# An adaLN block with a gated scan and a ternary FFN: the order of mixer end, FFN1(0) and FFN2 of tiles 0 and 1 changed, and two LN1 operations of tiles 2 and 3 on GpSimd

### What is the reference?

```python
def bitlinear(x, W, b):                # ternary weights, 8-bit activations per token
    w_scale = clip(mean(abs(W)), EPS)
    Wq = clip(round(W / w_scale), -1, 1) * w_scale
    x_scale = clip(max(abs(x), axis=-1), EPS)
    xq = clip(round(x * (127 / x_scale)), -128, 127) * (x_scale / 127)
    return xq @ Wq.T + b
...
# x: (8, 2048, 1024); W_f, W_i, W_h: (1024, 1024); W1: (4096, 1024); W2: (1024, 4096)
mod = (silu(c) @ wmod).reshape(8, 6, 1, -1)
sa, ca, ga, sb, cb, gb = (mod[:, i] for i in range(6))
ga, gb = sign_floor(ga), sign_floor(gb)      # sign * max(abs, 0.25)
h = layernorm(x) * (1 + ca) + sa             # LN1
f_pre, i_pre, h_pre = h @ W_f.T + b_f, h @ W_i.T + b_i, h @ W_h.T + b_h
# log_f, log_i from softplus of f_pre, i_pre; log_g(h_pre); a scan over the 2,048 tokens
x = x + ga * exp(log_h)
h = layernorm(x) * (1 + cb) + sb             # LN2
x = x + gb * bitlinear(gelu(bitlinear(h, W1, b1)), W2, b2)
```

### What does the change do?

It takes the three W1 items of half 1 into the middle of half 2, behind two columns of the modulation; makes the mean and 1/std of tile 1 earlier; and orders the end of the mixer, FFN1(0), FFN1(1) and FFN2 of tiles 0 and 1 anew: where the statistics, norm, maximum, transposes and scales of LN2 of tiles 1, 2 and 3 stand, which engine makes the affine of LN2 of tile 1 (ScalarE instead of VectorE), in what pieces the last scans and residual sums are made, and where modulation columns 40 to 47 are loaded and made. Buffers move to suit. And GpSimd makes LN1's subtraction of the mean and product with 1/std of tiles 2 and 3, four operations of 128 x 2048 a tile, while VectorE goes on with the gating, and then VectorE makes the affine.

```diff
-ABS_PLAN = {1: "aaa", 2: "ddmmaammmm", 3: "maaamaaaaa", 4: "ddmmaammmm", 5: "maaamaaaa",
+ABS_PLAN = {1: "", 2: "ddmmaaaaammmm", 3: "maaamaaaaa", 4: "ddmmaammmm", 5: "maaamaaaa",
             6: "ddaaaa"}
-ABS_MID = {2: 2, 3: 3, 4: 2, 5: 3, 6: 4}
-ABS_END = {1: 3, 3: 5, 5: 4}
+ABS_MID = {2: 5, 3: 3, 4: 2, 5: 3, 6: 4}
+ABS_END = {3: 5, 5: 4}
 ABS_KIND = "".join(c for h in range(1, 7) for c in ABS_PLAN[h] if c != "m")
...
     jobs += [("keep", 1, i) for i in range(KEPT)]
-    jobs += [("tern", 1, 7)] + [("mod", 40 + i) for i in range(4)]
-    jobs += [("tern", 1, 8 + i) for i in range(8)]
-    jobs += [("mod", 44 + i) for i in range(4)]
+    jobs += [("tern", 1, 7 + i) for i in range(9)]
+    jobs += [("mod", 40 + i) for i in range(8)]
     jobs += [("tern", 1, i) for i in range(16, 32)]
     return jobs
...
         for e in range(3):
             E.dma_start(out=mw(e), in_=wmx[e]).then_inc(sMW[e], 16)
-        E.wait_ge(sPr[11], 16)
+        E.wait_ge(sPr[14], 16)
         E.dma_start(out=mw(3), in_=wmx[3]).then_inc(sMW[3], 16)
-        E.wait_ge(sPr[14], 16)
+        ring_wait(E, job_index("mod", 15))
...
-        E.wait_ge(sMix, 3 * 10)
+        E.wait_ge(sMix, 3 * 14)
         E.dma_start(out=wide(xt(3), KC), in_=wide(xL[3], KC)).then_inc(sX[3], 16)
         def tern_round(m, i):
...
             E.wait_ge(sTq, 32 + 4 * (d + 1))
             E.dma_start(out=w2qd[d], in_=W2S[d % 4]).then_inc(sWs[d % 4], 16)
+        def norm(n):
+            E.wait_ge(sMix, 24 * (n - 1))
+            E.wait_ge(sRs, n + 1)
+            for half in range(2):
+                c = wide(ch(HS[n % 2], 4 * half, 4), 4)
+                E.tensor_tensor(c, wide(xt(n, 4 * half, 4), 4), rep(MB, 4),
+                                ALU.subtract).then_inc(sNp, 1)
+                E.wait_ge(sNp, 3 * n - 5 + 2 * half)
+                E.tensor_tensor(c, c, rep(RB, 4),
+                                ALU.mult).then_inc(sNa if half else sNp, 1)
+
+        norm(2)
+        norm(3)
         for i in range(32):
             tern_round(0, i)
...
             if q == 24:
                 E.wait_ge(sX2, 8)
                 stats(4, xt(0))
+            if q == 28:
+                E.wait_ge(sX2, 16)
+                stats(5, xt(1))
             if q == 30:
                 abs_sum(0)
                 max_transposes(0)
         scale_bcast(0)
         for p in range(NP):
             ffn1_pair(0, p)
-            if p == 1:
-                E.wait_ge(sBv, 1)
-                E.wait_ge(sX2, 16)
-                stats(5, xt(1))
-            if p == 7:
-                E.wait_ge(sMn, 6)
-                E.wait_ge(sVr, 6)
+            if p == 10:
                 max_transposes(1)
-            if p == 10:
+            if p == 12:
                 scale_bcast(1)
         for p in range(NP):
...
                 stats(6, xt(2))
-            if n == 8:
+            if n == 10:
                 E.wait_ge(sMn, 7)
                 E.wait_ge(sVr, 7)
                 max_transposes(4)
-            if n == 9:
+            if n == 11:
                 scale_bcast(4)
-            if n == 10:
+            if n == 12:
                 E.wait_ge(sBv, 5)
                 E.wait_ge(sX2, 32)
                 stats(7, xt(3))
         for p in range(NP):
             ffn1_pair(2, p)
-            if p == 0:
+            if p == 1:
                 E.wait_ge(sMn, 8)
                 E.wait_ge(sVr, 8)
...
                 hc = 2 * p + c
                 E.activation(ch(H1[t % 2], hc), ch(ET[g % 2], c), AF.Gelu,
                              bias=B1V[:, hc:hc + 1]).then_inc(sGe, 1)
+
+        def h2_affine(n):
+            E.wait_ge(sNa, n + 1)
+            for k in range(KC):
+                c = ch(HS[(n % 4) % 2], k)
+                E.activation(c, c, AF.Identity, scale=CB1[:, k:k + 1],
+                             bias=slot(3)[:, k:k + 1]).then_inc(sH2, 1)
         def abs_sums(first, count):
...
                     E.wait_ge(sX[1], 16)
                     squares(1, 0, xt(1, 0, 4))
                     squares(1, 1, xt(1, 4, 4))
+                    mean(1)
+                    rstd(1)
                 if t in (1, 2) and s == 0 and i in (0, 2):
...
                         E.wait_ge(sX2, 8)
                     squares(4, i // 2, xt(0, 2 * i, 4))
+                if i == 3 and h == 6:
+                    E.wait_ge(sX2, 16)
+                    squares(5, 0, xt(1, 0, 4))
+                    squares(5, 1, xt(1, 4, 4))
+                if h == 7 and i == 0:
+                    mean(5)
+                if h == 7 and i == 1:
+                    rstd(5)
                 if i == 1 and h < 7:
-                    if h == 1:
-                        mean(1)
...
-        squares(5, 0, xt(1, 0, 4))
-        squares(5, 1, xt(1, 4, 4))
+        gate_sig(7)
         tern_sign(0, 4)
         tern_sign(0, 5)
-        gate_sig(7)
-        mean(5)
-        for n in range(6, 9):
-            tern_sign(0, n)
-        rstd(5)
         for p in range(NP):
             gelu_pair(0, p)
-            for n in range(9 + 3 * p, min(12 + 3 * p, 32)):
+            for n in range(6 + 3 * p, min(9 + 3 * p, 32)):
                 tern_sign(0, n)
+            if p == 5:
+                h2_affine(5)
             if p >= 10:
                 abs_item(1, KEPT + 2 * (p - 10))
                 abs_item(1, KEPT + 2 * (p - 10) + 1)
-            if p == 10:
+            if p == 12:
                 scale_evac(1, BS1[1], B127X)
         for p in range(NP):
             gelu_pair(1, p)
             if p < 10:
                 if p == 6:
-                    E.wait_ge(sX2, 32)
+                    E.wait_ge(sSc, 8)
                 abs_item(1, (KEPT + 12 + 2 * p) % 32)
                 abs_item(1, (KEPT + 13 + 2 * p) % 32)
...
                 tern_sign(1, 2 * (p - 13))
                 tern_sign(1, 2 * (p - 13) + 1)
-        for n in range(6, 10):
+        for n in range(6, 16):
             tern_sign(1, n)
         scale_evac(3, BS2[1], B127[:])
-        for n in range(10, 16):
-            tern_sign(1, n)
         E.wait_ge(sX2, 24)
-        E.wait_ge(sTq, 42)
+        E.wait_ge(sTq, 46)
         squares(6, 0, xt(2, 0, 4))
         squares(6, 1, xt(2, 4, 4))
...
                 magnitude(tmp, ch(buf, k, 2))
                 settle()
                 small(E.tensor_tensor(LMX[:], LMX[:], tmp, ALU.max))
+                if n == 4 and k == 4:
+                    var(5)
         def x_quant(t, c):
...
                 norm_mul(n, half, half == 1)
                 if half == 0:
                     settle()
+                else:
+                    E.wait_ge(sNa, n + 1)
+                for k in range(4 * half, 4 * half + 4):
+                    affine(n, k, CA1, slot(0), sHh)
+
+        def ln1_affine(n):
+            for half in range(2):
+                if half == 0:
+                    E.wait_ge(sNp, 3 * n - 4)
                 else:
                     E.wait_ge(sNa, n + 1)
...
         for h in range(1, 2 * T):
             t, s = h // 2, h % 2
-            gate_sub(h - 1)
+            if h < 7:
+                gate_sub(h - 1)
             if h == 1:
                 gate_v(0)
+                var(1)
                 gate_scan(0)
-                var(1)
-                for j in range(16, 18):
-                    mod_col(j)
                 ln1_norm(1)
-                for j in range(18, 24):
+                for j in range(16, 24):
                     mod_col(j)
                 E.wait_ge(sMod, 24)
                 sign_floor(GAN, slot(2), -1.0)
...
                     var(t + 1)
                     plan(h, 0, 1)
-                    ln1_norm(t + 1)
                 else:
                     plan(h, 0, 4)
                 gate_v(h - 1)
+                if s == 1:
+                    ln1_affine(t + 1)
                 if s == 0:
-                    plan(h, 4, 8)
+                    plan(h, 4, len(ABS_PLAN[h]) - 2)
                 gate_scan(h - 1)
                 gate_x2(h - 1)
-                plan(h, 1 if s == 1 else 8, 99)
+                plan(h, 1 if s == 1 else len(ABS_PLAN[h]) - 2, 99)
                 if h == 5:
                     E.wait_ge(sMod, 40)
                     small(E.tensor_scalar(CB1[:], slot(4), 1.0, None, ALU.add))
...
             else:
                 w_scale(0)
                 scales(0, 0)
+                gate_sub(6)
+                x_quant(0, 0)
                 gate_sub(7)
-                x_quant(0, 0)
+                h2_norm(5, 0, to_act=True)
                 gate_v(6)
-                E.tensor_copy(CBG, CBC).then_inc(sCb, 1)
-        gate_scan(6)
-        E.wait_ge(sSc, 7)
-        settle()
-        var(5)
+                settle()
         for p in range(NP):
             ffn1_step(0, p)
             if p == 1:
+                gate_scan(6, 0, 2)
+            if p == 2:
+                gate_scan(6, 2, 4)
+                E.wait_ge(sSc, 7)
+                E.tensor_copy(CBG, CBC).then_inc(sCb, 1)
+            if p == 3:
```

(111 more changed lines are left out.)

1 line of the change is left out of this document (removed).

### Where does the old version spend its time?

How to read it: one execution, slowest core, us unless ns; L and a number is a source line. 1 busy time by engine, 2 the same in 40 slices (tenths; PEclk the granted TensorE clock), 3 DMA queues, 4 the chain that set the end, 5 groups by cost and what they waited for, 6 DMA issues and landing times.

```text
span 812.8 us, 9539 instructions; the slowest of 8 cores (804.2 to 812.8 us)
## 1 busy us (share of the span) xinstructions
PE 683.3 (84%) x3004; PEld 298.0 (37%) x3004; DVE 577.0 (71%) x762; ACT 391.4 (48%) x516; POOL 114.5 (14%) x90
## 2 busy tenths in 40 slices
PE   0459797998888675688998799499999999899997
PEld 0124243433333232233443244144444444344443
DVE  1571988889889799997899886736676789682222
ACT  2207757897995896559965534220243334000000
POOL 1010000000000599100015554300000000000000
PEclk9799999999998897799999899799999999999999
DMA  8999899648333629338918959401200000113111
GB/s 173 243 265 167 236 263 318 198 129 291 105 130 129 211 82 320 103 114 258 287 52 269 293 183 281 154 26 40 79 1 0 1 1 1 65 40 117 65 39 40
DMA packets 33457, 117.11 MB, mean 144 GB/s; under 512 B 3840, under 2 KB 3968, under 8 KB 32896
## 3 DMA queue, kind: packets, MB, share of 16 engines
q1 hardware_dynamic: 30240, 101.73, 39.1%
q0 software_dynamic: 2880, 14.68, 9.2%
q10 hardware_dynamic: 288, 0.10, 0.1%
HBM read 114.40 MB, written 12.58 MB: 156 GB/s over the span
## 4 chain that ended last, share of the span: by engine, by line
PE 37%; DVE 28%; DMA 12%; issue 9%; ACT 8%; SPq 4%; DVEq 1%; POOL 0%; ACTq 0%; POOLq 0%
PE PS L579 17%; PE PS L597 17%; SPq L407 4%; DMA R<-wmx 3%; DMA W1Q<-w1T 3%; DVE R L1064 3%; DVE R L987 3%; DMA R<-wmodC 2%; DVE HS L948 2%; DVE R L1122 2%; DMA W1Q<-wmodC 2%; DVE R L1066 2%; DMA out_img<-R 2%; DVE R L1080 1%; DVE RG L921 1%
## 5 line engine op out<-in xcount | busy, mean ns | idle before, releaser
L579 PE MATMUL PS<-HS,W1Q 128*128 128x512 bf16 x1024 | 232.1, 389 | 18.2 <-DVE R L1109 10.9
L597 PE MATMUL PS<-R 128*128 128x512 bf16 x1024 | 229.1, 386 | 5.3 <-ACT R L760 4.7
L528 PE MATMUL PS<-HS,R 128*128 128x512 bf16 x704 | 163.9, 392 | 22.3 <-ACT R L717 14.7
L579 PEld LDWEIGHTS PS<-HS,W1Q 128*128 128x128 fp8e4 x1024 | 101.6, 100 | 147.3 <-issue 34.9
L597 PEld LDWEIGHTS PS<-R 128*128 128x128 fp8e4 x1024 | 101.3, 99 | 132.0 <-issue 16.6
L778 ACT ACTIVATE R<-R,CPF 128x512 bf16<-128x512 f32 x128 | 85.2, 713 | 103.0 <-DVE R L1109 102.8
L528 PEld LDWEIGHTS PS<-HS,R 128*128 128x128 bf16 x704 | 70.0, 100 | 114.9 <-issue 40.9
L456 POOL TENSOR_SCALAR RG<-RG,WSI 128x1024 f32<-128x1024 f32 x39 | 57.5, 1482 | 281.0 <-DVE WSI L1026 244.5
L1153 DVE SCALAR_TENSOR_TENSOR R<-PS,GBW,SX 128x512 f32<-128x512 f32 x32 | 24.0, 749 | 96.5 <-PE PS L597 86.8
L1109 DVE TENSOR_TENSOR R<-PS,BS1a 128x1024 f32<-128x1024 f32 x32 | 38.9, 1219 | 17.4 <-PE PS L579 17.4
L1109 DVE TENSOR_TENSOR R<-PS,SX 128x1024 f32<-128x1024 f32 x32 | 39.0, 1220 | 13.1 <-PE PS L579 13.1
(11 more groups left out here) (132 smaller groups left out, 691.0 us busy)
## 6 DMA issues: line engine op xcount, KB each, us to landing
RG<-w2T SPq DMA_DIRECT2D x48, 512.0 KB, 6.0
RG<-w1T SPq DMA_DIRECT2D x33, 512.0 KB, 6.3
RG<-wmodC SPq DMA_DIRECT2D x20, 512.0 KB, 8.6
W1Q<-wmodC SPq DMA_DIRECT2D x17, 512.0 KB, 13.4
R<-w1T SPq DMA_DIRECT2D x16, 512.0 KB, 6.8
out_img<-R SPq DMA_DIRECT2D x32, 256.0 KB, 2.5
W1Q<-w1T SPq DMA_DIRECT2D x15, 512.0 KB, 13.5
R<-wmx POOLq DMA_DIRECT2D x8, 768.0 KB, 23.4
```

Source lines behind the costliest of these rows:

```text
L528: i = E.matmul(b[:, :], mw(e)[:, gi * 1024 + k * 128:gi * 1024 + (k + 1) * 128], ch(HS[t % 2], k), start=(k == 0), stop=(k == KC - 1))
L579: i = E.matmul(PS[bank + c][:, :], W1Q[:, hc * 1024 + k * 128:hc * 1024 + (k + 1) * 128], ch(HS[t % 2], k), start=(k == 0), stop=(k == KC ...
L597: i = E.matmul(ffn2_bank(n)[:, :], W2S[d % 4][:, kc * 128:(kc + 1) * 128], ch(H1[t % 2], kc), start=(kc == 0), stop=(kc == HC - 1))
```

### How fast was the old version?

| what | value |
|---|---|
| time, median of 3 runs | 819.74 us (818.46 to 820.06) |
| the profiled execution | 814.32 us, span of its slowest core 812.8 us |
| PE busy | 683.3 us (84%) |
| DVE busy | 577.0 us (71%) |
| ACT busy | 391.4 us (48%) |
| POOL busy | 114.5 us (14%) |
| chain that ended last | PE 37%, DVE 28%, DMA 12%, issue 9%, ACT 8% |
| HBM read, written | 114.40 MB, 12.58 MB |

### What did the forecast say?

Outside the matmuls it took the kernel to be bound by VectorE and what VectorE waits for. Gains of 4 + 15 + 10 + 3 less 5 gave 27 us off 819.7: 793 us, in 8 of 10 cases 779 to 807.

### What happened to the run time?

Change in run time: +2.3%.

The changed kernel takes 837.65 us in the median (834.52 to 838.38, 4 runs), the kernel before 819.1 us beside it; the ratio is 1.023 (95% interval 1.0201 to 1.0258). The prediction was 793 us, faster. In some executions, whatever the kernel, the cores of one die take some 45 us longer at a lower granted clock; the ratios and intervals here leave them out, and none of the changed kernel's was one. The profiled execution took 837.4 us.

A forecast was written before the change was run, and what follows sets the result against it.

The forecast's parts named there:

- the first affine come about 10 us after 1/std: Mixer, tiles 2 and 3: VectorE waits for the sigmoids, so its first affine comes about 10 us after 1/std, the last 12 to 17.
- TensorE's slack of some 10 us a tile: Mixer: TensorE has some 10 us a tile of slack while LN1 is made, but tile 3 becomes nearly bound by it.
- 5 us on GpSimd's work for both tiles: Mixer, LN1 of tiles 2 and 3: cost of GpSimd's four operations a tile, about 12 us, perhaps 16; 5 us lost.
- The adverse case: GpSimd over 5 us an operation, slowing VectorE: tiles 2 and 3 lose 15 us each, FFN1(0) gains nothing; 824 us; slower: 0.07.
- The gain of the reorder: Gains forecast for moved sums, FFN1(0), FFN2's later transposes and moved mod columns: 4, 15, 10 and 3 us.
- The three absolute sums moved a half later, 4 us: ScalarE's sums behind half 1 move one half later, behind VectorE's items, against TensorE's 5.14 us stop: about 4 us gained.
- The start of FFN1(0) and its length, 15 us: Tile 0's scales no longer queue behind gate subtractions; tile 1's LN2 moves, removing a 10.86 us stop: 15 us gained.
- ScalarE hold the stage: FFN1(0): after the gain, ScalarE's signs, Gelus, sigmoids and sums, an estimated 85 of the stage's 93 us, limit it.
- FFN2's later transposes, 10 us: FFN2 of tiles 0 and 1: tile 2's transposes come two groups later, over the 10.60 us stop: 10 us gained.
- the modulation columns behind the scales, 3 us: Four mod columns move behind the scales of tile 1: about 3 us gained.

### Why was the prediction wrong?

**The main cause.** GpSimd's LN1 of tiles 2 and 3 makes the kernel slower, by 20 us: with LN1 put back on VectorE and the rest of the change left in, it took 817.31 us, 20.3 us less than the changed kernel's 837.65; put alone into the kernel before, it cost 21.7 us. The reorder is worth nothing in sum (0.9979 of before, interval 0.9955 to 1.0003).

**The mechanism.** Two things add up, and both come of GpSimd. First, the two engines take turns, instruction by instruction: beside GpSimd's operations of 4.07 us, gating operations of VectorE of 2.29 us took 5.45 and 5.96 us, and GpSimd's third and fourth took 6.11 and 5.93. Second, GpSimd is slow: its four operations are 16.3 us a tile undisturbed, VectorE's own four 4.9. So the first affine, which TensorE waits for, reached it 20.7 us after 1/std (at 172.29 us; the norm began at 151.59) and the scan began after 22.7 us instead of 12.7. TensorE's stops ahead of tiles 2 and 3 grew to 15.8 and 17.5 us, 27.6 us more in sum; some 7 us of other stops in the mixer went, and FFN1(0) began 20.5 us later than with LN1 on VectorE.

Either of the two is enough by itself. With GpSimd making the same arithmetic into a buffer that nobody reads, and VectorE making the norm itself, the kernel took 840.18 us, as slow as with the real work moved: taking turns alone costs that. With the affine ahead of the gating it took 834.29 us: there the gating kept its 2.3 us an operation, and waiting for GpSimd's result still left 17.0 us of the loss. In the changed kernel, by an estimate from its rows, they share it: undisturbed, GpSimd's fourth operation would end 16.5 us after 1/std and let TensorE run from some 16 us after 1/std instead of 20.7, so of the 10 us a tile taking turns is 4 to 5 and GpSimd's latency the rest. No run tried that split.

The Trainium skill says of such pairs, in SBUF — State Buffer, section Who interferes with whom, that a VectorE instruction with two SBUF inputs, or one in a two-port mode, and a GpSimd instruction that reads SBUF take a shared port as an exclusive lock for the whole instruction. The gating operations (two SBUF inputs) agree with it. The affines, with one input, were drawn out too: four went from 1.38 to 8.83 us beside the shadow work, which fits a two-port mode; no run shows in which mode they ran.

**The step that failed.** The prediction had the first affine come about 10 us after 1/std and the last after 12 to 17, let TensorE's slack of some 10 us a tile absorb most of it, and put 5 us on GpSimd's work for both tiles. Its start was right: the gating began 5.0 us after 1/std, as it said, and GpSimd's own time was 16.3 us for its 12 to 16. What it left out is that the engines exclude each other. The two gating operations took 11.4 us instead of 4.6 and the first affine 4.2 instead of 0.40, so the first affine was done after 20.6 us and the last after 22.8. The slack was about as large as it said: at 1/std TensorE still had 5.0 us of work, and later stops of 4.3 us in tile 2 went. But by the same rows a last affine after 16 to 17 us would already cost some 5 us in each tile, not 5 for both. The cost measured was 20.3 us. The warning stood in the trace of before, where four scans that take 4.8 us elsewhere took 8.0 while GpSimd was rounding (from its chain of work that ended last):

```profile
283.60 8.04 DVE R L987 x4
```

The adverse case that it named, GpSimd needing over 5 us an operation and slowing VectorE for a loss of 15 us a tile, had the direction and the mechanism, but an operation of 4.07 us was enough, and it was given 7 in 100. Its price of 824 us does not follow from its terms either: 819.7 + 30 with 17 us of gains left is 833 us.

**The gain of the reorder, 32 us in the sum, was nil.** That is the second step that failed, and the larger one in the sum. Term by term, in the kernel with the reorder alone:

- *The three absolute sums moved a half later, 4 us.* The stop of 5.14 us that ScalarE's wait for a load had made became one of 7.48 us: five sums in a row, 5.3 us of ScalarE, now stand ahead of an evacuation in the middle of a half. That is read from the traces; it wasn't tried alone.
- *The start of FFN1(0) and its length, 15 us.* TensorE's stop there fell from 5.75 to 4.75 us, but the mixer's tile 2 was already 2.4 us late (159.3 us for 156.9) and the statistics of tile 1's LN2 had moved in ahead of the stage, which began 4.0 us later; it was 5.8 us shorter (87.3 us for 93.1). The prediction had ScalarE hold the stage, with an estimated 85 of its 93 us. It does not: before the change ScalarE was busy for 67.0 us of the stage and VectorE for 86.8 (stretch, its length, then PE, PEld, DVE, ACT, POOL; granted clock, share and rate of DMA):

```profile
274.36:367.50 93.14, 67.96 (x272) 28.20 (x273) 86.81 (x93) 67.04 (x83) 51.15 (x30) 0.85 0.50 161
```

With the reorder and GpSimd's rounding of W1 made on half the columns, the stage took 77.2 us, ScalarE's busy time stayed at 68.5 us (68.8), VectorE's fell from 78.1 to 67.8 us with the same instructions, and the kernel took 805.78 us. The rounding takes its turns from VectorE in the same way; the term left out was the same one.
- *FFN2's later transposes, 10 us, and the modulation columns behind the scales, 3 us.* The 10.60 us stop at the transposes went, as forecast. But the eight modulation loads in one block hold ring slots until VectorE is through with tile 1's quantization: GpSimd waited 29.89 us for a W2 item, TensorE then 6.70 us for the signs, and the stage gained 3.0 us, which FFN1(1) lost again (68.5 us for 64.6; the residual sums moved into it are a possible reason, not tried). With that stream in its old order and the rest of the reorder kept, the kernel took 806.58 us, 10.7 us less: the later transposes are worth about what was forecast (FFN2 131.8 us for 142.9 before), and the new places of the loads, the columns and the signs around them, which were put back together, took it back.

### What carries over to other kernels?

Do not count GpSimd as a lane beside VectorE for elementwise work of the kinds seen here (VectorE reading two operands from SBUF, or making the bf16 affine): write both engines' instructions of the stretch into one queue and add them up, and ask of the work that is moved whether its GpSimd time is shorter than its VectorE time (here 4.07 us for 1.23). Then ask when its last result arrives, and who waits for it. A row of before in which a VectorE instruction takes longer than its like elsewhere, while GpSimd is busy, shows the price. And when loads are moved in a shared ring, look at when their slots come free, not only at when their data is used: a stop removed at one place was made again by a block of loads that nothing urgent consumed.

### What did the runs show of the hardware?

- GpSimd's tensor-by-tensor operation on 128 x 2048 bf16 took 4.05 to 4.07 us with nothing beside it, VectorE's 1.22 to 1.23 us: 3.3 times. On 128 x 1024 it took 2.12 us.
- VectorE's evacuation in FFN1, which reads one operand from PSUM and one from SBUF, took 1.20 to 1.23 us both beside GpSimd's rounding and without it; in SBUF, scans of 128 x 512 f32 went from 1.2 to about 2 us apiece, maxima of 128 x 1024 bf16 from 0.68 to as much as 1.56 and magnitudes from 0.41 to as much as 1.16. The Trainium skill, SBUF — State Buffer, section Who interferes with whom, says that a VectorE instruction with at most one SBUF input and outside the two-port modes does not contend with GpSimd; the trace agrees.
- Shorter GpSimd instructions did not free VectorE: with eight of 2.12 us instead of four of 4.07, VectorE's four affines took 8.83 us, about one turn between two of GpSimd's.
- Around the stops of 16 and 17 us TensorE's granted clock was down: 0.72 and 0.67 in the mean of the two stretches of the changed kernel between 1/std and the scan, in a mix of its levels of 1.2 and 2.4 GHz:

```profile
151.40:174.40 23.00, 7.23 (x30) 2.86 (x29) 17.73 (x11) 19.59 (x28) 20.12 (x4) 0.72 0.38 119
215.40:238.40 23.00, 5.51 (x22) 2.07 (x21) 17.73 (x11) 20.36 (x27) 20.14 (x4) 0.67 0.25 87
```

What it cost is small: the 120 matmuls after the first stop took 27.52 us, 0.229 each, where matmuls elsewhere in the mixer take 0.216 to 0.219: by this estimate some 1.5 us.
